# A fused language-model kernel: the tower's second layer norm folded into the next layer's mixing weights, rows gathered and turned as they are needed, filler rows sent by SP

## The chip, the cores and the metric

One NeuronCore of a Trainium2 chip runs the whole program in one launch. The metric is device microseconds from the first to the last instruction. The names of the engines: PE (TensorE, matrix products and transposes), DVE (VectorE), ACT (ScalarE), POOL (GpSimd) and SP (SyncE, which here only starts transfers).

## The reference, cut to what matters

Three parts follow one another on 4096 tokens of 256 features: a tower of six layers, an attention block, a mixture of experts. The change touches the tower alone (and one clearing of semaphores at the start of attention):

```python
x = emb_table[source]                                  # 4096 x 256
for i in range(6):
    heads = einsum('bld,hkd->blhk', x, Wq[i]).reshape(B, L, 256)
    z1 = heads @ Wo[i].T
    a1 = layernorm(z1 + x, ln1_w[i], ln1_b[i])
    h  = relu(a1 @ ff_w1[i].T + ff_b1[i])              # 1024 wide
    z2 = h @ ff_w2[i].T + ff_b2[i]
    x  = layernorm(z2 + a1, ln2_w[i], ln2_b[i])
```

All is float32. Products that need the accuracy are made in three passes: each operand is split into a high part (fp32r) and the rest, and high x high, high x low and low x high are summed in PSUM.

## The kernel before, in words

The tower works on 8 groups of 512 tokens (NG, G), and one group in one layer is a *slot*: 48 slots, group by group inside a layer. `Wq` and `Wo` of a layer are multiplied on the chip and the identity is added, so that `z1 + x` is one product, `x @ mix[l]`.

At the start, for each of the 8 groups: POOL gathers the embedding rows by four indirect transfers into `xn[g % 2]`; PE turns them (L302) into `ps_feat`; ACT copies them to `x32`, features on the partitions (L204); for the first six groups PE multiplies the two mixing matrices of layer g (L312) and DVE adds the identity (L439). DVE also splits the 8 pieces of the first layer's feed-forward weights (L429, L436). Only after all 8 groups does PE wait for `mix_ready` 6 and `x_ready` 8 and run `mixing(0)` and `forward(0, 0)`.

Then the slots run. In slot s PE issues, in this order: `mixing(s + 1)` (24 products of 256 columns into `ps_tok`, tokens on the partitions), `up(0)`, `up(1)`, then for m = 2 to 7 `up(m)` and `down(m - 2)` (6 products of 512 columns each); after m = 3 `forward(0, s + 1)`, which turns the first normalisation's rows back to features (8 transposes), after m = 5 `back(s - 1)`, which turns `u2` of the slot before to tokens; then `down(6)`, `forward(1, s - 1)` (8 transposes of the second normalisation) and `down(7)`.

DVE serves this in program order: `residual(s - 1)` (L490, `u2` = product + bias + `a32`), `statistics(0, s + 1)` (L460, L466, L469: mean and variance of the mixed rows, read from `ps_tok`), `low_hidden(0)` (L496, the low part of the hidden activations, one for each m), `reciprocal(0, s + 1)`, `low_hidden(1)` and `(2)`, `split_x(s + 2)` (L446 to L451), `low_hidden(3)`, `split_a`, `low_hidden(4)` and `(5)`, `statistics(1, s - 1)`, `low_hidden(6)`, `reciprocal(1, s - 1)`, one piece of the next layer's weights, `low_hidden(7)`. `down(m)` on PE waits for `low_hidden(m)`. ACT runs `hidden(m)` (L252, L253), the square roots (L208), `normalise` of both norms (L218, four instructions each, from `ps_tok`), `scale_first` (L228, weight and bias of the first norm) and `scale_second` (L239, of the second, which writes the next layer's `x32`). Before its first slot ACT also starts the transfers of the filler rows: one for the spare rows of the output and five of up to 910 KB for `rows_for`, which the expert stage needs much later (L261, L265).

PE is shared by everything, one queue in order. `slots` unrolls slots 0 and 1 and puts the rest into loops over pairs.

Of the kernel before, what the change touches and what calls it, by code (L numbers as in the profile page):

```python
# [44 lines left out]
def tower(nc, ctx, io, x32, rows_for, acc):  # L45
# [34 lines left out]
    rstd = [sb(f"t_rstd{i}", [P, GT]) for i in (1, 2)]  # L80
# [12 lines left out]
    qo_loaded = [sem(f"t_qo_loaded{i}") for i in range(2)]  # L93
# [17 lines left out]
    u2_ready = sem("t_u2_ready")  # L111
    stats_done = [sem(f"t_stats_done{i}") for i in (1, 2)]
# [6 lines left out]
    a32_ready = sem("t_a32_ready")  # L119
    a_hi_done = sem("t_a_hi_done")  # L120
# [7 lines left out]
    SLOTS = LAYERS * NG  # L128
    LN1_W, LN1_B, LN2_W, LN2_B, FF_B2 = (DC * i for i in range(5))

    def slots(eng, body):


        for b in range(2):
            body(b, 0, b, 0)
        with eng.Fori(1, NG // 2) as j:
            for b in range(2):
                body(j * 2 + b, 0, b, 0)
        with eng.Fori(0, NG // 2) as j:
            for b in range(2):  # L140
                body(j * 2 + (NG + b), 1, b, 1)
        with eng.Fori(1, LAYERS // 2) as pair:
            for par in range(2):
                with eng.Fori(0, NG // 2) as j:
                    for b in range(2):
                        body(pair * (2 * NG) + j * 2 + (par * NG + b), pair * 2 + par, b, par)
# [11 lines left out]
    @block.sync  # L158
    def _(sp):
        sp.dma_start(ids[:], io["ids"]).then_inc(ids_loaded, 16)  # L160
        sp.dma_start(vec[:], io["vec"]).then_inc(vec_loaded, 16)
        sp.dma_start(b1[:], io["b1"]).then_inc(vec_loaded, 16)


        for g in range(NG):
            if g < LAYERS:
                if g >= 2:
                    sp.wait_ge(mix_done, g - 1)
                sp.dma_start(a32[:, g % 2, :, :], io["wqo"][g]).then_inc(qo_loaded[g % 2], 16)
            if g >= 2:  # L170
                sp.wait_ge(w_split, g - 1)
            sp.dma_start(w_stage[:, g % 2, :], io["wf"][g]).then_inc(stage_loaded[g % 2], 16)
        with sp.Fori(0, SLOTS // 2) as i:
            for b in range(2):
                sp.wait_ge(w_split, i * 2 + (NG + b - 1))
                sp.dma_start(w_stage[:, b, :], io["wf"][(i * 2 + (NG + b)) % SLOTS]).then_inc(stage_loaded[b], 16)

    @block.gpsimd
    def _(pool):
# [6 lines left out]
        pool.memset(fill[:], 0.0).then_inc(fill_ready, 1)  # L186
        pool.wait_ge(fill_ready, 1)
        pool.iota(fill[:].bitcast(I32)[:, D:D + 1], pattern=[[0, 1]], base=N_TOK, channel_multiplier=1).then_inc(fill_ready, 1)

        pool.wait_ge(ids_ready, 1)  # L190
        for g in range(NG):
            if g >= 2:
                pool.wait_ge(rows_turned, g - 1)
            for t in range(GT):
                pool.indirect_dma_start(out=xn[g % 2][:, t, :], out_offset=None, in_=io["emb"],
                                        in_offset=bass.IndirectOffsetOnAxis(ap=idu[:, g * GT + t:g * GT + t + 1], axis=0),
                                        ).then_inc(rows_loaded[g % 2], 16)

    @block.scalar
    def _(act):  # L200
        act.wait_ge(vec_loaded, 32)
        for g in range(NG):
            act.wait_ge(rows_turned, g + 1)
            act.activation(x32[:, :, g * G:(g + 1) * G], ps_feat[:], ACT.Copy).then_inc(x_ready, 1)  # L204
# [5 lines left out]
        def normalise(n, k, first, last):  # L210
            if first == 0:
                act.wait_ge(nmr_done[n], k + 1)
                if not (isinstance(k, int) and k == 0):
                    act.wait_ge(fwd_done[n], k)
                elif n == 0:
                    act.wait_ge(rows_turned, NG)
            for t in range(first, last):
                ins = act.activation(xn[n][:, t, :], ps_tok[:, t, :], ACT.Identity,  # L218
                                     scale=rstd[n][:, t:t + 1], bias=nmr[n][:, t:t + 1])
            if last == GT:  # L220
                ins.then_inc(xn_ready[n], 1)
# [11 lines left out]
        def scale_second(k, l):  # L233
            count = held(act, k + 1)
            act.wait_ge(vec_loaded, 32)
            act.wait_ge(fwd_done[1], count)
            g = k % NG
# [4 lines left out]
            ins.then_inc(x_ready, 1)  # L242

        def hidden(s, l, m):
            before = m >= 2 or not (isinstance(s, int) and s == 0)
# [7 lines left out]
            act.activation(h_hi[:, m, :], ps_h[:, m % 2, :], ACT.Relu, bias=b1[:, l, m:m + 1]).then_inc(h_hi_ready, 1)  # L253

        root(0, 0)
        normalise(0, 0, 0, GT)
        act.wait_ge(mix_ready, LAYERS)
        scale_first(0, 0, 0)

        act.wait_ge(fill_ready, 2)  # L260
        act.dma_start(acc[N_TOK:, :], fill[:, 0:D]).then_inc(filled, 16)  # L261
        by_row = rows_for.rearrange("(e r) c -> r e c", e=E)
        for t in range(ET):
            n = P if t < ET - 1 else LAST_ROWS
            act.dma_start(by_row[t * P:t * P + n], fill[0:n, :].unsqueeze(1).to_broadcast([n, E, REC])).then_inc(filled, 16)  # L265

        def body(s, l, b, par):
            two = not (isinstance(s, int) and s == 0)
            l_next, l_prev = ((s + 1) // NG) % LAYERS, (s - 1) // NG
            hidden(s, l, 0)  # L270
            hidden(s, l, 1)
            root(0, s + 1)
            hidden(s, l, 2)
            normalise(0, s + 1, 0, GT)
            hidden(s, l, 3)
            scale_first(s + 1, l_next, 1 - b)
# [3 lines left out]
            if two:  # L280
                root(1, s - 1)
                normalise(1, s - 1, 0, GT)
            hidden(s, l, 7)
            if two:
                scale_second(s - 1, l_prev)
        slots(act, body)
        root(1, SLOTS - 1)
        normalise(1, SLOTS - 1, 0, GT)
        scale_second(SLOTS - 1, LAYERS - 1)
# [3 lines left out]
    def _(pe):  # L293
        pe.wait_ge(eye_ready, 2)
        ident_ap = eye[:, 0, 0:P]
        for g in range(NG):
            pe.wait_ge(rows_loaded[g % 2], 16 * GT * (g // 2 + 1))
            if g >= 1:
                pe.wait_ge(x_ready, g)
            for t in range(GT):  # L300
                for c in range(DC):
                    tr = pe.transpose(ps_feat[:, c, t * P:(t + 1) * P], xn[g % 2][:, t, c * P:(c + 1) * P], ident_ap)  # L302
            tr.then_inc(rows_turned, 1)
            if g >= LAYERS:
                continue

            pe.wait_ge(qo_loaded[g % 2], 16 * (g // 2 + 1))
            if g >= 2:
                pe.wait_ge(mix_ready, g - 1)
            for kc in range(DC):  # L310
                for hc in range(DC):
                    mm = pe.matmul(ps_h[:, g % 2, kc * D:(kc + 1) * D], a32[:, g % 2, 0, hc * D + kc * P:hc * D + (kc + 1) * P],  # L312
                                   a32[:, g % 2, 1, hc * D:(hc + 1) * D], start=(hc == 0), stop=(hc == DC - 1))
            mm.then_inc(mix_done, 1)

# [6 lines left out]
        def mixing(k):  # L322

            pe.wait_ge(x_split, k + 1)
            if isinstance(k, int) and k < 3:
                if k >= 1:
                    pe.wait_ge(xn_ready[0], k)
            else:
                pe.wait_ge(xn_ready[1], k - 2)
# [7 lines left out]
        def forward(n, k):  # L337

            pe.wait_ge(xn_ready[n], k + 1)
            for c in range(DC):  # L340
                for t in range(GT):
                    tr = pe.transpose(ps_feat[:, c, t * P:(t + 1) * P], xn[n][:, t, c * P:(c + 1) * P], ident_ap)
            tr.then_inc(fwd_done[n], 1)

        def back(k):
            pe.wait_ge(u2_ready, k + 1)
            pe.wait_ge(xn_ready[0], k + 3)
# [5 lines left out]
        def up(s, b, par, m):  # L353
            if m == 0:
                pe.wait_ge(a_split, s + 1)
            if not (isinstance(s, int) and s == 0 and m < 2):
# [6 lines left out]
        def down(s, par, k):  # L363
            if k == 0 and not (isinstance(s, int) and s == 0):
# [3 lines left out]
            for oc in range(DC):  # L368
                mm = passes(ps_y[:, oc, :], (w2(w_hi, par, k, oc), w2(w_lo, par, k, oc)),
                            (h_hi[:, k, :], h_lo[:, k, :]), k == 0, k == FC - 1)  # L370
# [8 lines left out]
        def body(s, l, b, par):  # L379
            two = not (isinstance(s, int) and s == 0)  # L380
            mixing(s + 1)
# [3 lines left out]
            for m in range(2, FC):  # L385
                up(s, b, par, m)
                down(s, par, m - 2)
                if m == 3:
                    if isinstance(s, int) and s < 2:
                        pe.wait_ge(a32_ready, s + 1)  # L390
                    else:
                        pe.wait_ge(x_ready, s + (NG - 1))
                    forward(0, s + 1)
                if m == 5 and two:
                    back(s - 1)
            down(s, par, FC - 2)
            if two:
                pe.wait_ge(a32_ready, s + 2)
# [1533 lines left out]
```

## Time and profile before

| | |
|---|---|
| three runs, us | 3195.32, 3198.9, 3201.23 (median 3198.9) |
| span of the profiled execution, us | 3198.2 |
| instructions | 58709 |
| busy over the span: PE, DVE, ACT, POOL | 91%, 57%, 50%, 14% |

The profile has one core and one execution; its span is the execution's own time from the first to the last instruction, with nothing outside it to be added. Matrix products are pipelined, so their durations overlap (512 columns: 0.39 us of duration, one every 0.23 us); for PE the starts are the better measure. In a row of the timeline a bracket holds the engine's idle time ahead of the instruction and what ended it.

### The profile page before, as it was taken

What the parts mean: (1) busy time and instruction counts of PE and PEld (TensorE: products, weight loads), DVE (VectorE), ACT (ScalarE), POOL (GpSimd) and SP (SyncE); (2) the same over time, 40 slices, a digit from 0 to 9 for tenths busy, and PEclk for the clock granted to TensorE, in tenths of its full rate; (3) what the DMA queues carried; (4) which work ended last, traced back from release to release, by engine and by line L of the source; (5) the groups of instructions that cost most, each with busy time, mean ns of one, the idle gap of its engine ahead of it and who ended that gap; (6) DMA issues with size and microseconds to landing.
All of it is one profiled execution on the core that took longest, in us unless ns stands there. A gap on an engine that the chain in (4) does not pass through costs nothing. (4 is left out here: it accounts for less than half of the span.)

```text
span 3198.2 us, 58709 instructions
## 1 busy us (share of the span) xinstructions
PE 2922.1 (91%) x21972; PEld 2542.4 (79%) x21972; DVE 1835.2 (57%) x3414; ACT 1595.6 (50%) x2709; POOL 441.6 (14%) x325
## 2 busy tenths in 40 slices
PE   4999999999999999986999977899996999999995
PEld 4888888888888888875778866787876888899995
DVE  3566666666665666655857664876756434444441
ACT  1556655665555565655455544445553333444442
POOL 4000000000000000001110100111113143243532
PEclk8999999999999999998999998999997899999998
DMA  7100000000000000000000000000002112233321
GB/s 160 45 7 10 10 10 10 10 7 10 10 10 10 10 10 7 10 5 13 9 16 7 15 7 8 9 15 9 7 15 86 35 35 38 73 74 83 86 69 19
DMA packets 54838, 86.19 MB, mean 27 GB/s; under 512 B 8839, under 2 KB 34670, under 8 KB 54728
## 3 DMA queue, kind: packets, MB, share of 16 engines
q1 hardware_dynamic: 32816, 62.31, 6.4%
q0 software_dynamic: 16560, 16.89, 3.9%
q10 hardware_dynamic: 5352, 5.46, 0.6%
q8 instruction: 77, 1.26, 0.2%
q14 instruction: 33, 0.27, 0.0%
HBM read 62.30 MB, written 27.62 MB: 28 GB/s over the span
## 5 line engine op out<-in xcount | busy, mean ns | idle before, releaser
L252 ACT ACTIVATE t_h<-t_ps_h,t_b 128x512 f32<-128x512 f32 x384 | 266.3, 693 | 418.0 <-issue 349.9
L496 DVE TENSOR_TENSOR t_h_lo<-t_h,t_h_hi 128x512 fp32r<-128x512 f32 x384 | 265.2, 691 | 246.2 <-ACT t_h_hi L253 246.2
L318 PE MATMUL t_ps_h<-t_a_hi,t_w_hi 128*128 128x512 f32 x768 | 313.9, 409 | 9.8 <-ACT t_h_hi L253 8.1
L318 PE MATMUL t_ps_y<-t_h_hi,t_w_hi 128*128 128x512 f32 x768 | 303.3, 395 | 5.0 <-DVE t_h_lo L496 3.3
L320 PE MATMUL t_ps_y<-t_h_hi,t_w_lo 128*128 128x512 f32 x768 | 301.3, 392 | 0.0
L319 PE MATMUL t_ps_h<-t_a_lo,t_w_hi 128*128 128x512 f32 x768 | 300.9, 392 | 0.0
L320 PE MATMUL t_ps_h<-t_a_hi,t_w_lo 128*128 128x512 f32 x768 | 300.3, 391 | 0.0
L319 PE MATMUL t_ps_y<-t_h_lo,t_w_hi 128*128 128x512 f32 x768 | 299.6, 390 | 0.0
L1597 PE MATMUL e_ps<-e_f_hi,e_w_hi 128*128 (+2 forms) x704 | 258.9, 368 | 25.4 <-DVE e_f_lo L1727 25.4
L253 ACT ACTIVATE t_h_hi<-t_ps_h,t_b 128x512 fp32r<-128x512 f32 x384 | 265.0, 690 | 0.0
L1599 PE MATMUL e_ps<-e_f_hi,e_w_lo 128*128 (+2 forms) x704 | 255.1, 362 | 0.0
L1598 PE MATMUL e_ps<-e_f_lo,e_w_hi 128*128 (+2 forms) x704 | 254.6, 362 | 0.0
L218 ACT ACTIVATE t_xn<-t_ps_tok,t_nmr,t_rstd 128x256 f32<-128x256 f32 x388 | 187.4, 570 | 47.6 <-DVE t_nmr L475 47.6
L716 POOL MEMSET a_ident<- 128x128 f32 x1 | 0.2, 204 | 1386.7 <-POOLq L1846 1386.7
L318 PEld LDWEIGHTS t_ps_h<-t_a_hi,t_w_hi 128*128 128x128 f32 x768 | 144.9, 189 | 53.9 <-ACT t_h_hi L253 30.1
L910 PE MATMUL a_ring<-a_y_hi,a_w_hi 128*128 128x512 f32 x384 | 160.4, 418 | 29.6 <-ACT a_q_t L796 14.7
L1168 DVE STREAM_TRANSPOSE a_p_diag<-a_scratch 32x1024 f32<-32x1024 f32 (+1 forms) x160 | 180.7, 1130 | 10.0 <-PE a_quad L1032 7.2
L460 DVE BATCH_NORM_STATS2 t_stats<-t_ps_tok 128x6 f32<-128x256 f32 x388 | 138.3, 419 | 77.7 <-PE t_ps_tok L320 69.1
L318 PEld LDWEIGHTS t_ps_y<-t_h_hi,t_w_hi 128*128 128x128 f32 x768 | 144.4, 188 | 43.3 <-issue 14.7
L320 PEld LDWEIGHTS t_ps_h<-t_a_hi,t_w_lo 128*128 128x128 f32 x768 | 144.5, 188 | 31.0
L1597 PE MATMUL e_ps<-e_w_hi,e_g_hi 128*128 128x256 f32 x592 | 166.3, 281 | 2.8 <-ACT e_g_hi L1545 1.9
L320 PEld LDWEIGHTS t_ps_y<-t_h_hi,t_w_lo 128*128 128x128 f32 x768 | 144.4, 188 | 30.4
(252 smaller groups left out, 6893.0 us busy)
## 6 DMA issues: line engine op xcount, KB each, us to landing
e_w_stage<-in_we SPq DMA_DIRECT2D x64, 384.0 KB, 3.1
t_w_stage<-in_wf SPq DMA_DIRECT2D x56, 256.0 KB, 2.6
a_w_stage<-in_wa SPq DMA_DIRECT2D x17, 512.0 KB, 3.5
rows_for<-t_fill ACTq DMA_DIRECT2D x5, 910.0 KB
e_xr<-rows_for SPq DMA_DIRECT2D x7, 650.0 KB
out<-e_ht SPq DMA_DIRECT2D x8, 512.0 KB, 3.2
out<-e_yo POOLq DMA_DIRECT2D x8, 512.0 KB
t_a<-in_wqo SPq DMA_DIRECT2D x6, 512.0 KB, 5.6
```

What stands on the lines that cost most here:

```text
L218: ins = act.activation(xn[n][:, t, :], ps_tok[:, t, :], ACT.Identity, scale=rstd[n][:, t:t + 1], bias=nmr[n][:, t:t + 1])
L252: act.activation(h32[:, m % 2, :], ps_h[:, m % 2, :], ACT.Relu, bias=b1[:, l, m:m + 1])
L253: act.activation(h_hi[:, m, :], ps_h[:, m % 2, :], ACT.Relu, bias=b1[:, l, m:m + 1]).then_inc(h_hi_ready, 1)
L318: pe.matmul(out, lhs[0], rhs[0], start=start, stop=False)
L319: pe.matmul(out, lhs[0], rhs[1], start=False, stop=False)
L320: return pe.matmul(out, lhs[1], rhs[0], start=False, stop=stop)
L496: dve.tensor_tensor(h_lo[:, m, :], h32[:, m % 2, :], h_hi[:, m, :].bitcast(F32), ALU.subtract).then_inc(h_lo_ready, 1)
L910: pe.matmul(out, lhs[0], rhs[0], start=start, stop=False)
L1168: ins = dve.transpose(p_diag[rows, u % 2, 0:2 * T * BLOCKS[local], rows], scratch[rows, u % 2, 0:2 * T * W].rearrange("p (n k) -> p n k", ...
L1597: pe.matmul(out, lhs[0], rhs[0], start=start, stop=False, skip_group_check=check)
L1598: pe.matmul(out, lhs[0], rhs[1], start=False, stop=False, skip_group_check=check)
L1599: return pe.matmul(out, lhs[1], rhs[0], start=False, stop=stop, skip_group_check=check)
```

## The change

- **Second norm folded.** In layers 0 to 4 the second norm's rows are no longer normalised, turned and scaled. `u2` itself is kept: POOL copies it into `x32` (`keep`). Mean, weight and bias go into the next layer's mixing matrix: `mix[l]` becomes `diag(ln2_w) (Wq Wo + I)` less its column mean, and `mix_c[l]` is the bias times that matrix. What is left is a factor for each token, the reciprocal of its standard deviation (`r_all`), which DVE applies to the mixed rows together with `mix_c`: `scaled_z`, four `scalar_tensor_tensor` instructions of 256 columns, from `ps_tok` into `z` in SBUF. The first norm's statistics and `normalise_first` then read `z`. The last layer keeps the old way (`normalise_last`, `forward_last`, `scale_last`).
- **Mixing matrices made on the way.** Layer 0's is made at the start. Those of layers 1 to 5 are made in slots 0 to 4: PE `multiply_mix` (4 products of 256 columns) after m = 2 and `average_mix` (4 more) after m = 4, DVE `raw_mix` and `centred_mix`.
- **Own rows only.** Slot 0 starts after two groups have been turned; groups 2 to 7 are turned one by one (group 2 ahead of slot 0, groups 3 to 7 in slots 0 to 4, at m = 6), and `read_rows` copies each to `x32`. The 8 weight pieces of layer 0 stand between DVE's first steps. In slots 0 to 7 `back` moves from m = 5 to m = 7, and the second norm's statistics to the slot's end.
- **Filler rows by SP**, after the loads of layer 1's weights, and no longer by ACT ahead of slot 0.
- `h_hi` and `h_lo` become rings of 4 in place of 8. Slots 0 to 7 are unrolled, so are the first two and the last two slots of the last layer. In slot 47 there is no mixing and no first norm for a slot that does not exist. The weights of the first layer are no longer loaded once more during the last.

```diff
+        def scaled_z(k, l):
+
+            dve.wait_ge(z_done, k + 1)
+            if in_first(k, NG - 1):
+                dve.wait_ge(fill_ready, 3)
+            else:
+                dve.wait_ge(rstd_done[1], k - (NG - 1))
+            if not is_at(k, 0):
+                dve.wait_ge(fwd_done[0], k)
+            at = (k % NG) * GT
+            for t in range(GT):
+                ins = dve.scalar_tensor_tensor(out=z[:, t, :], in0=ps_tok[:, t, :], scalar=r_all[:, bass.ds(at + t, 1)],
+                                               in1=mix_c[:, l, :], op0=ALU.mult, op1=ALU.add)
+            ins.then_inc(z_ready, 1)
...
-                dve.wait_ge(z_done, k + 1)
+                dve.wait_ge(z_ready, k + 1)
...
-                ins = dve.bn_stats(stats[n][:, t, :], ps_tok[:, t, :])
+                ins = dve.bn_stats(stats[n][:, t, :], z[:, t, :] if n == 0 else ps_tok[:, t, :])
...
+        def keep(k, g):
+            count = held(pool, k + 1)
+            pool.wait_ge(eye_ready, 2)
+            pool.wait_ge(u2_ready, count)
+            pool.tensor_copy(x32[:, :, bass.ds(g * G, G)], u2[:]).then_inc(u2_kept, 1)
...
+        def raw_mix(l):
+
+            dve.wait_ge(mix_done, l + 1)
+            dve.tensor_tensor(mix_raw[:], ps_tok[:, 0:DC, :], eye[:], ALU.add).then_inc(mix_raw_done, 1)
+            for kc in range(DC):
+                dve.tensor_copy(b_wide[:, kc, :], vec[:, l - 1, LN2_B + kc:LN2_B + kc + 1].to_broadcast([P, P]))
+            dve.wait_ge(mix_raw_done, l)
+            for kc in range(DC):
+                ins = dve.tensor_scalar(mix_w[:, kc, :], mix_raw[:, kc, :], vec[:, l - 1, LN2_W + kc:LN2_W + kc + 1], None, ALU.mult)
+            ins.then_inc(mix_w_ready, 1)
+
+        def centred_mix(l):
+
+            dve.wait_ge(mix_mean_done, l)
+            dve.wait_ge(mix_w_ready, l)
+            for kc in range(DC):
+                dve.tensor_tensor(mix[:, l, kc * D:(kc + 1) * D], mix_w[:, kc, :], ps_tok[:, 2, :], ALU.subtract)
+            dve.tensor_copy(mix_c[:, l, :], ps_tok[:, 3, :]).then_inc(mix_ready, 1)
...
+        def average_mix(l):
+
+            pe.wait_ge(mix_w_ready, l)
+            pe.wait_ge(fill_ready, 3)
+            for kc in range(DC):
+                pe.matmul(ps_tok[:, 2, :], part_n[:], mix_w[:, kc, :], start=(kc == 0), stop=(kc == DC - 1))
+            for kc in range(DC):
+                mm = pe.matmul(ps_tok[:, 3, :], b_wide[:, kc, :], mix_raw[:, kc, :], start=(kc == 0), stop=(kc == DC - 1))
+            mm.then_inc(mix_mean_done, 1)
...
-        pe.wait_ge(mix_ready, LAYERS)
-        mixing(0)
-        pe.wait_ge(x_ready, NG)
-        forward(0, 0)
...
+        turn_rows(0)
+        multiply_mix(0)
+        turn_rows(1)
+        mixing(0, False)
+        pe.wait_ge(rows_read, 2)
+        forward_first(0)
+        turn_rows(2)
...
-                if m == 5 and two:
+                if m == 2 and in_first(s, LAYERS - 2):
+                    multiply_mix(s + 1)
+                if m == 4 and in_first(s, LAYERS - 2):
+                    average_mix(s + 1)
...
+                if m == 6 and in_first(s, NG - 4):
+                    turn_rows(s + 3)
+                if m == (7 if early else 5) and two:
                     back(s - 1)
             down(s, par, FC - 2)
-            if two:
-                pe.wait_ge(a32_ready, s + 2)
-                forward(1, s - 1)
+            if last:
...
+                forward_last(s - 1)
             down(s, par, FC - 1)
...
+        piece(0, 0, 0, 0)
+        dve.wait_ge(mix_done, 1)
...
+        piece(1, 0, 1, 1)
+        piece(2, 0, 0, 2)
         split_x(0)
+        piece(3, 0, 1, 3)
+        scaled_z(0, 0)
         statistics(0, 0)
-        reciprocal(0, 0)
+        piece(4, 0, 0, 4)
+        reciprocal_first(0)
+        piece(5, 0, 1, 5)
         split_x(1)
         split_a(0, 0)
+        piece(6, 0, 0, 6)
+        piece(7, 0, 1, 7)
...
-        act.dma_start(acc[N_TOK:, :], fill[:, 0:D]).then_inc(filled, 16)
...
+        sp.dma_start(acc[N_TOK:, :], fill[:, 0:D]).then_inc(filled, 16)
```

## Rows read from the trace of the kernel before

**Rows 1.** The page, part 1: busy time, share and instructions by engine.
```profile
PE 2922.1 (91%) x21972; PEld 2542.4 (79%) x21972; DVE 1835.2 (57%) x3414; ACT 1595.6 (50%) x2709; POOL 441.6 (14%) x325
```

**Rows 2.** Windows: stretch, length, busy us (instructions) by engine, clock, DMA share, GB/s.
```profile
40.00:60.00 20.00, 8.24 (x41) 6.89 (x40) 7.55 (x14) 2.99 (x3) 6.62 (x7) 0.73 0.79 139
600.00:1000.00 400.00, 396.73 (x2046) 331.96 (x2045) 245.03 (x603) 236.05 (x428) 0.00 (x0) 1.00 0.03 9
```

**Rows 3.** Timeline of the start, slots 0 and 1: start us, us, what.
```profile
16.49 0.69 DVE L439 TENSOR_TENSOR t_mix<-t_ps_h,t_eye 128x512 f32<-128x512 f32 x1 [8.37 <-PE t_ps_h L312]
...
51.15 0.43 DVE L429 CAST t_w_hi<-t_w_stage 128x512 fp32r<-128x512 f32 x1 [2.27 <-DMA t_w_stage<-in_wf]
...
54.56 0.68 DVE L451 TENSOR_TENSOR t_mix_lo<-t_mix,t_mix_hi 128x512 fp32r<-128x512 f32 x1
...
58.67 0.56 PE L318 MATMUL t_ps_tok<-t_mix_hi,t_x_hi 128*128 128x256 f32 x1
...
70.13 0.56 PE L318 MATMUL t_ps_tok<-t_mix_hi,t_x_hi 128*128 128x256 f32 x1
...
71.55 9.86 ACTq L265 DMA_DIRECT2D rows_for<-t_fill  x5
...
82.82 0.79 PE L318 MATMUL t_ps_h<-t_a_hi,t_w_hi 128*128 128x512 f32 x1 [5.53 <-ACT t_h_hi L253]
...
104.75 0.28 PE L318 MATMUL t_ps_tok<-t_mix_hi,t_x_hi 128*128 128x256 f32 x1
```

**Rows 4.** Timeline of the start, a product of two mixing matrices.
```profile
38.61 1.89 PE L312 MATMUL t_ps_h<-t_a 128*128 128x256 f32 x8
```

**Rows 5.** Timeline of PE in later slots.
```profile
216.81 0.28 PE L318 MATMUL t_ps_tok<-t_mix_hi,t_x_hi 128*128 128x256 f32 x1
...
719.48 1.04 PE L342 MATMUL t_ps_feat<-t_eye,t_xn 128*128 128x128 f32 x8
720.72 0.47 PE L318 MATMUL t_ps_y<-t_h_hi,t_w_hi 128*128 128x512 f32 x1 [0.21 <-DVE t_h_lo L496]
...
722.19 0.28 PE L318 MATMUL t_ps_tok<-t_mix_hi,t_x_hi 128*128 128x256 f32 x1
...
724.94 0.28 PE L320 MATMUL t_ps_tok<-t_mix_hi,t_x_lo 128*128 128x256 f32 x1
...
729.52 0.39 PE L318 MATMUL t_ps_y<-t_h_hi,t_w_hi 128*128 128x512 f32 x1
...
747.65 1.04 PE L342 MATMUL t_ps_feat<-t_eye,t_xn 128*128 128x128 f32 x8
748.73 0.47 PE L318 MATMUL t_ps_y<-t_h_hi,t_w_hi 128*128 128x512 f32 x1
...
1341.26 0.28 PE L318 MATMUL t_ps_tok<-t_mix_hi,t_x_hi 128*128 128x256 f32 x1
```

**Rows 6.** Timeline of DVE from the end of one slot into the next.
```profile
719.88 0.69 DVE L496 TENSOR_TENSOR t_h_lo<-t_h,t_h_hi 128x512 fp32r<-128x512 f32 x1 [1.82 <-ACT t_h_hi L253]
722.58 1.41 DVE L490 SCALAR_TENSOR_TENSOR t_u<-t_ps_y,t_vec,t_a 128x512 f32<-128x512 f32 x2 [2.00 <-PE t_ps_y L320]
725.26 1.43 DVE L460 BATCH_NORM_STATS2 t_stats<-t_ps_tok 128x6 f32<-128x256 f32 x4 [1.28 <-PE t_ps_tok L320]
...
727.21 0.17 DVE L469 TENSOR_SCALAR t_ve<-t_mv 128x4 f32<-128x4 f32 x1
```

**Rows 7.** Timeline of ACT at the same place.
```profile
720.91 1.45 ACT L239 ACTIVATE x<-t_ps_feat,t_vec 128x512 f32 x2 [1.06 <-PE t_ps_feat L342]
```

**Rows 8.** Groups of DVE by form: count, busy us, mean ns, idle before.
```profile
L1756 DVE SCALAR_TENSOR_TENSOR e_lg<-e_hot,e_lg 128x256 f32<-128x256 f32 x1 | 0.4, 426 | 0.0
```

**Rows 9.** Groups of POOL by form.
```profile
L757 POOL COPY a_v_by_t<-a_v_t 128x2048 f32<-128x2048 f32 x12 | 46.2, 3846 | 429.8 <-ACT a_v_t L802 429.8
```

**Rows 10.** Timeline of POOL and DVE at the start of attention.
```profile
1438.11 7.49 POOL L721 MEMSET a_p_diag<- 128x4096 f32 x2
...
1442.43 3.19 DVE L1098 TENSOR_SCALAR a_q_t<-a_q_t 128x4 f32<-128x4 f32 x1
```

More of the change, by code:

```diff
@@ L184, in _, with gather @@
                            pattern=[[-P, DC], [1, D]], channel_multiplier=-1).then_inc(eye_ready, 1)
[L186 to L191, printed above, removed]
+        def gather(g):
             if g >= 2:
@@ L208, in root, with normalise_first, normalise_last @@
             act.activation(std[n][:], var_eps[n][:], ACT.Sqrt).then_inc(std_done[n], 1)
[L210 to L221, printed above, removed]
+        def normalise_first(k):
+            act.wait_ge(nmr_done[0], k + 1)
+            for t in range(GT):
+                ins = act.activation(z[:, t, :], z[:, t, :], ACT.Identity, scale=rstd[:, t:t + 1], bias=nmr[0][:, t:t + 1])
+            ins.then_inc(xn_ready[0], 1)
+        def normalise_last(k):
+            count = held(act, k - (LAST - 1))
+            act.wait_ge(vec_loaded, 32)
+            act.wait_ge(nmr_done[1], count)
+            if not is_at(k, LAST):
+                before = held(act, k - LAST)
+                act.wait_ge(fwd_done[1], before)
+            for t in range(GT):
+                at = (k % NG) * GT + t
+                ins = act.activation(xn2[:, t, :], ps_tok[:, t, :], ACT.Identity,
+                                     scale=r_all[:, bass.ds(at, 1)], bias=nmr[1][:, t:t + 1])
+            ins.then_inc(xn_ready[1], 1)
         def scale_first(k, l, b):
@@ L279, in body @@
             hidden(s, l, 6)
-            if two:
+            early = in_first(s, NG - 1)
+            if two and not early:
                 root(1, s - 1)
-                normalise(1, s - 1, 0, GT)
+            if last:
+                normalise_last(s - 1)
             hidden(s, l, 7)
-            if two:
-                scale_second(s - 1, l_prev)
+            if last:
+                scale_last(s - 1)
+            if in_first(s, NG - 4):
+                read_rows(s + 3)
+            if two and early:
+                root(1, s - 1)
         slots(act, body)
         root(1, SLOTS - 1)
-        normalise(1, SLOTS - 1, 0, GT)
-        scale_second(SLOTS - 1, LAYERS - 1)
+        normalise_last(SLOTS - 1)
+        scale_last(SLOTS - 1)
         act.wait_ge(filled, 16 * (1 + ET))
@@ L363, in down @@
         def down(s, par, k):
[L364 removed]
+            if k == 0 and not is_at(s, 0):
                 pe.wait_ge(u2_ready, s)
@@ L507, in body @@
             if two:
-                residual(s - 1, 1 - b, (s - 1) // NG)
-            statistics(0, s + 1)
+                residual(s - 1, 1 - b, (s - 1) // NG, last)
+            if goes_on(s):
+                scaled_z(s + 1, (s + 1) // NG)
+                statistics(0, s + 1)
             low_hidden(s, 0)
-            reciprocal(0, s + 1)
+            if goes_on(s):
+                reciprocal_first(s + 1)
             low_hidden(s, 1)
             low_hidden(s, 2)
-            split_x(s + 2)
+            if in_first(s, LAYERS - 2):
+                raw_mix(s + 1)
@@ L515, in body @@
+            if goes_on(s, 2):
+                split_x(s + 2)
             low_hidden(s, 3)
-            split_a(s + 1, 1 - b)
+            if goes_on(s):
+                split_a(s + 1, 1 - b)
             low_hidden(s, 4)
+            if in_first(s, LAYERS - 2):
+                centred_mix(s + 1)
             low_hidden(s, 5)
-            if two:
+            if two and not early:
                 statistics(1, s - 1)
             low_hidden(s, 6)
-            if two:
-                reciprocal(1, s - 1)
@@ L525, in body @@
-            piece(s, b, par)
+            if two and not early:
+                reciprocal_second(s - 1, last)
+            if not is_at(l, LAYERS - 1):
+                piece(s + NG, 1 - par, b, s % NG)
             low_hidden(s, 7)
-        def piece(s, b, par):
-            g = s % NG
-            n = s + NG
-            dve.wait_ge(stage_loaded[b], (n // 2) * 16 + 16)
-            dve.tensor_copy(w_hi[1 - par][:, g, :], w_stage[:, b, :]).then_inc(hi_written, 1)
-            dve.wait_ge(hi_written, n + 1)
-            dve.tensor_tensor(w_lo[1 - par][:, g, :], w_stage[:, b, :], w_hi[1 - par][:, g, :].bitcast(F32),
-                              ALU.subtract).then_inc(w_split, 1)
+            if two and early:
+                statistics(1, s - 1)
+                reciprocal_second(s - 1, last)
@@ L537, in _ @@
         slots(dve, body)
-        residual(SLOTS - 1, 1, LAYERS - 1)
+        residual(SLOTS - 1, 1, LAYERS - 1, True)
         statistics(1, SLOTS - 1)
-        reciprocal(1, SLOTS - 1)
+        reciprocal_second(SLOTS - 1, True)
+    return range(vec_loaded.num, filled.num + 1)
 HEADS = 16
```

326 lines of the change are left out of this document (211 added, 115 removed).

## The prediction

> **What bounds the kernel now.** I read the page first. PE is busy for 91% of the span, no other engine above 57% [rows 1], so PE's queue is the suspect, but a share over three different stages proves little. The windows separate the tower. From 600 to 1000 us PE is busy for 396.7 of 400 us at the full clock; from 40 to 60 us only for 8.2 of 20 [rows 2]. So the tower has two regimes, and the change has a part in each: a start in which PE waits for a chain of other engines, and steady slots in which every microsecond taken from PE's queue is a microsecond of the end, as long as no wait takes its place.
>
> The timeline gives the sizes. 40 slots lie between the mixings at 216.81 and 1341.26: 28.11 us each [rows 5]. Slot 0 begins with its mixing at 70.13 and slot 1 at 104.75 [rows 3]: 34.6 us for a slot that has neither the second norm's transposes nor `back`. What the reader is to see there is the 5.53 us gap at 82.82: `up(2)` waits for ACT's hidden activations, and ACT had been issuing filler transfers since 71.55, for 9.86 us [rows 3].
>
> **The change part by part.**
>
> *A. The start.* Before, mixing(1), the first instruction of slot 0, starts at 70.13. After, its chain is this. DVE adds the identity to the first mixing matrix until 17.18 (16.49 + 0.69, rows 3): the gather of group 0 and the product in front of it keep their order, so I keep the time. Then DVE has piece(1), piece(2), split_x(0). One piece and one split_x took from 51.15 to 55.24, 4.1 us [rows 3]; another piece is 0.43 + 0.68, so 5.2, and the split is ready at 22.4. From mixing(0) to mixing(1) it took 11.46 us before (58.67 to 70.13, rows 3): product, statistics, root, normalise, transposes. After, the same stretch also holds scaled_z (1.6, below), piece(4) ahead of the reciprocal (1.1), and, since turn_rows(2) stands ahead of mixing(1) and waits for `a32`, scale_first (0.4 of lag and 1.45, the like instruction of rows 7) and 8 transposes (1.04 at full clock in rows 5, about 2 at half). That is 18.0, so mixing(1) starts at 22.4 + 18.0, about 40.5 to 41. DVE's pieces 5, 6 and 7, split_x(1) and split_a end some 2 us later, which mixing(1) covers. The clock is low in such a start (0.73 from 40 to 60 us [rows 2]; a first mixing product took 0.56 us at 70.13 and 0.28 in a later slot [rows 3, 5]), and I leave slot 0 one slow mixing, 1.4 us. Slot 0 is then 28.11 − 1.26 (B) − 0.9 (`back`) + 1.4 = 27.4, without the filler's gap, because SP is held by those transfers and not ACT. Slot 1 starts at 68.4 in place of 104.75: **−36**. Bounds: the loads of pieces 3 to 7 each wait for a split, and row 51.15 shows DVE held 2.3 us by one; three such make −29. A chain 4 us shorter, with one slow transposition and the lags saved, makes −40.
>
> *B. The second norm's transposes.* In slots 1 to 40 `forward(1)` goes. It cost from 719.48 to 720.72 in one slot and from 747.65 to 748.73 in the next [rows 5]: 1.24 and 1.08, of which some is a wait for `low_hidden(7)`, late because ACT normalised first (it ended at 720.57, PE went on 0.15 later [rows 5, 6]). The first product behind a gap takes 0.1 more. Together 1.26 a slot; with ACT's four normalise instructions gone the wait goes with it. 40 × 1.26 = **−50**; if the wait stays, 40 × 0.9 = −36.
>
> *C. A new wait at down(0).* scaled_z is put between mixing and statistics on DVE, and `low_hidden(0)` is queued behind them; PE's down(0) waits for that. In a steady slot the last mixing product ends at 725.22 and down(0) starts at 729.52: 4.30 us of room [rows 5]. Statistics start at 725.26, 0.04 after the product; their last instruction starts at 727.21, and an instruction behind it can start 0.12 later, so 2.07 from the first; `low_hidden` takes 0.69 and PE follows 0.15 later [rows 5, 6]. That leaves 4.30 − 2.07 − 0.69 − 0.15 − 0.05 = 1.34 us for scaled_z and its own lag. Its four instructions: no row has this form. Four reads of 256 columns from PSUM took 1.43 as statistics [rows 6]; one scalar_tensor_tensor of 256 columns in SBUF took 0.426 [rows 8], four are 1.70 without overlap; 512 columns from PSUM took 1.41 for two [rows 6]. I take 1.6. The lag: statistics wait for one semaphore, 0.04; `residual`, with two waits and an address worked out from the loop, started at 722.58, and the product it waits for, which starts one step of 0.23 ahead of 722.19 and lasts 0.39, ended at 722.35, so 0.23; `scale_second`, with two such addresses, 0.39 after the transposes (720.52 to 720.91) [rows 5 to 7]. scaled_z has three waits and two such addresses: 0.39 in the 36 slots inside loops, 0.1 in the 11 unrolled ones. So PE waits 1.6 + 0.39 − 1.34 = 0.65, and 0.09 for the first product behind a gap: 0.74 × 36 + 0.45 × 11 = **+32**. Bounds 0.15 and 1.0 a slot: +7 and +47. Behind the late `low_hidden(0)` stand reciprocal and `low_hidden(1)`; the normalise they feed has a `down` and an `up` to spare, so nothing further moves.
>
> The Trainium skill's VectorE: DVE Perf Modes (the TRN2 errata) gives an SBUF source 62 cycles less of fixed cost than a PSUM source; by it statistics read from `z` would end sooner and the sum would be an estimated 3 us smaller. No row has statistics of an SBUF source.
>
> *D. Work moved into slots 0 to 4.* A product of two mixing matrices takes 1.89 us at full clock [rows 4]; multiply_mix and average_mix have as many columns each: 5 × 3.8 = 19. Before, they hid under the gathers. Five turn_rows at 0.9 are 4.5. **+23**; between +19 (overlaps) and +29 (DVE late for average_mix by 1 us a slot). DVE's own mixing steps, some 3.5 us a slot, fit: it is busy for 245 of 400 us [rows 2].
>
> *E. The end.* Slot 47 loses a mixing (722.19 to 725.06, 2.87) and 0.9 of transposes [rows 5]: **−4**.
>
> *Nothing for the rest.* POOL was idle in the tower [rows 2] and has 26 us for each copy until the next `residual`. ACT loses work. The filler transfers of SP delay only loads that are due eight slots later. The ring of 4 asks for no wait: an `up` already stands behind the `down` that frees its place.
>
> Sum: −36 − 50 + 32 + 23 − 4 = −35. The profiled execution's span is 3198.2, the median 3198.9; 3198.2 − 35 = 3163, **3163**.
>
> **The rivals.**
>
> *C is hidden.* If the register work runs ahead and scaled_z takes 1.43, C is +7 to +15 and the time 3138 to 3146. For it: the sequencer often runs ahead of DVE. Against: at this place DVE has nothing to run behind; it stands idle for 1.28 us ahead of the statistics [rows 6].
>
> *The start gives less.* With −29 for A and +29 for D the time is 3176; PE's clock, low after each gap, could add a few.
>
> *DVE is held by POOL's copy, and the kernel is slower.* `keep` starts with `u2`, at 724.0, right ahead of scaled_z. A DVE instruction of 4 columns took 3.19 us while POOL was in a memset [rows 10], 0.17 elsewhere [rows 6]: the two engines can hold each other. POOL's copy of 2048 columns took 3.85 us [rows 9], so 1024 are about 1.9 and end at 726.0, 0.4 us into scaled_z: 47 × 0.4 = +19, 3182. It decides when copy and hold cost DVE 0.75 us a slot beyond my C (35/47); scaled_z at twice its time (+1.6) would give 3163 + 75 = 3238. Against it: the 3.19 us instruction read and wrote SBUF alone, scaled_z reads PSUM. The Trainium skill's GPSIMD Engine Reference (Specifications) has contention only for DVE instructions with two SBUF inputs or in a two-port mode; by that rule, which rows 10 do not contradict, scaled_z is not held and this adds nothing.
>
> *It cancels out.* C at 1.0 and D, A at their dear ends: −29 − 50 + 47 + 29 − 4 = −7, within 0.2% with a little more.
>
> **How the numbers follow.** Likeliest, as summed, 3150 to 3174: 0.55. C hidden: 0.2. The start gives less, or POOL costs the 0.4 (3174 to 3192): 0.14. Cancelled (3192 to 3205): 0.06. Slower: 0.05. A measurement of this kernel tells about 0.2%, 6.4 us, from no change. Faster by more than that: 0.55 + 0.2 + 0.14 = 0.89. The range 3137 to 3190 leaves out 0.06 and 0.05 above and a little below.
>
> **What would show it.** A: mixing(1) at about 41 us, no gap at up(2). B: down(7) right behind down(6). C: a gap of 0.5 to 0.8 us ahead of down(0), released by `low_hidden`. A slot of 28.11 − 1.26 + 0.74, 27.6 us. D: slots 0 to 4 longer than slots 5 and 6 by 4 to 5. The prediction is wrong if down(0) waits over 1.5 us, if mixing(1) starts after 50, or if POOL's copies lie over stretched DVE instructions.

## The result and the profile after

The changed kernel takes 3159.86 us (median of 4 runs, 3153.24 to 3164.92) beside 3197.77 for the kernel before on the same chip: a ratio of 0.9877, 95% interval 0.9865 to 0.9889, faster by 38 us. The forecast was 3163, with a range of 3137 to 3190. The profiled execution after has a span of 3155.2 us.

The page, part 1, of the changed kernel (it answers to [rows 1]): busy time, share and instructions.

```profile
PE 2893.9 (92%) x21660; PEld 2507.3 (79%) x21660; DVE 1889.3 (60%) x3560; ACT 1470.1 (47%) x2462; POOL 485.2 (15%) x368
```

PE is still the engine that sets the end; it has 28 us less to do. DVE has 54 us more and ACT 125 us less: the second norm's work has gone from ACT to DVE. Whether that costs anything isn't seen in these totals but in the windows and in the order of a slot.

The windows of the changed kernel, same stretches as [rows 2] (length, busy PE, PEld, DVE, ACT, POOL, then the clock, DMA share, GB/s).

```profile
40.00:60.00 20.00, 19.77 (x96) 16.75 (x95) 15.53 (x38) 10.83 (x18) 3.78 (x4) 0.91 0.32 80
600.00:1000.00 400.00, 392.48 (x1983) 325.84 (x1982) 265.37 (x649) 193.81 (x343) 15.29 (x15) 1.00 0.03 10
```

The start shows the gain: from 40 to 60 us PE is busy for 19.77 us, where it was for 8.24. The steady stretch shows a loss: 392.48 of 400 in place of 396.73. PE now waits for something in every slot.

PE's timeline of the start, of the changed kernel (answers to [rows 3]): start, us, what, and the idle time before.

```profile
22.91 0.48 PE L407 MATMUL t_ps_tok<-t_mix_hi,t_x_hi 128*128 128x256 f32 x1 [4.81 <-DVE t_mix_lo L583]
...
34.96 1.94 PE L434 MATMUL t_ps_feat<-t_eye,t_z 128*128 128x128 f32 x8 [7.42 <-ACT t_z L278]
38.59 1.94 PE L381 MATMUL t_ps_feat<-t_eye,t_xn 128*128 128x128 f32 x8 [1.69 <-ACT t_a L299]
40.18 0.56 PE L407 MATMUL t_ps_tok<-t_mix_hi,t_x_hi 128*128 128x256 f32 x1
...
72.48 0.28 PE L407 MATMUL t_ps_tok<-t_mix_hi,t_x_hi 128*128 128x256 f32 x1
...
198.77 0.28 PE L407 MATMUL t_ps_tok<-t_mix_hi,t_x_hi 128*128 128x256 f32 x1
...
280.31 0.28 PE L407 MATMUL t_ps_tok<-t_mix_hi,t_x_hi 128*128 128x256 f32 x1
```

Mixing(1), the first instruction of slot 0, starts at 40.18, 30 us earlier than before. The chain in front of it is the one the prediction wrote down: product, statistics and normalise, eight transposes, scale_first, then group 2's transposes. At `up(2)` of slot 0 no gap is left. The three rows after it are the starts of slots 1, 5 and 8.

One steady slot, PE (the wait, and the first and last mixing products) and then DVE of the changed kernel (answers to [rows 5, 6]).

```profile
721.51 0.28 PE L407 MATMUL t_ps_tok<-t_mix_hi,t_x_hi 128*128 128x256 f32 x1
...
724.26 0.28 PE L409 MATMUL t_ps_tok<-t_mix_hi,t_x_lo 128*128 128x256 f32 x1
...
729.66 0.47 PE L407 MATMUL t_ps_y<-t_h_hi,t_w_hi 128*128 128x512 f32 x1 [0.54 <-DVE t_h_lo L657]
...
749.27 0.28 PE L407 MATMUL t_ps_tok<-t_mix_hi,t_x_hi 128*128 128x256 f32 x1
```

```profile
725.09 1.66 DVE L597 SCALAR_TENSOR_TENSOR t_z<-t_ps_tok,t_r_all,t_mix_c 128x256 f32<-128x256 f32 x4 [1.62 <-PE t_ps_tok L409]
726.78 1.41 DVE L607 BATCH_NORM_STATS2 t_stats<-t_z 128x6 f32<-128x256 f32 x4
728.29 0.38 DVE L613 BATCH_NORM_AGGREGATE t_mv<-t_stats 128x2 f32<-128x6 f32 x4
728.71 0.17 DVE L616 TENSOR_SCALAR t_ve<-t_mv 128x4 f32<-128x4 f32 x1
728.82 0.69 DVE L657 TENSOR_TENSOR t_h_lo<-t_h,t_h_hi 128x512 fp32r<-128x512 f32 x1
```

The reader is to see the wait of term C as it was forecast: down(0) at 729.66 stood idle for 0.54 us, released by `low_hidden` (0.15 behind the end of its 0.69 us), and `low_hidden` starts at once behind the last instruction of the statistics. DVE is not short of time: it idled for 1.62 us right ahead of scaled_z. Its *order* makes PE wait. The last mixing product ends at 724.54 and scaled_z starts 0.55 us later; in the next slot, whose last product ends at 752.30, it starts at 752.51, 0.21 later. In the slots that are unrolled it starts 0.04 later; slot 5, where that product ends at 201.80, is shown first, then the slot at 752:

```profile
201.52 0.28 PE L409 MATMUL t_ps_tok<-t_mix_hi,t_x_lo 128*128 128x256 f32 x1
752.02 0.28 PE L409 MATMUL t_ps_tok<-t_mix_hi,t_x_lo 128*128 128x256 f32 x1
```

```profile
201.84 1.66 DVE L597 SCALAR_TENSOR_TENSOR t_z<-t_ps_tok,t_r_all,t_mix_c 128x256 f32<-128x256 f32 x4 [1.46 <-PE t_ps_tok L409]
752.51 1.66 DVE L597 SCALAR_TENSOR_TENSOR t_z<-t_ps_tok,t_r_all,t_mix_c 128x256 f32<-128x256 f32 x4 [1.45 <-PE t_ps_tok L409]
```

The mixings lie 27.41 and 27.76 us apart in turn in slots 8 to 39 (27.58 in the mean; 27.6 was forecast), 27.18 in slots 5 to 7, 31.57 in slots 1 to 4, and 28.5 to 29.1 in the last layer.

### The profile page after: what moved, and what is told of

Same layout as the page of the kernel before. It is cut to its first block and busy times, and to the rows that moved or that the text cites. A ratio compares the mean times of both kernels' runs of the same rounds, so it can differ in the third digit from the quotient of the medians.

```text
span 3155.2 us, 57657 instructions
## 1 busy us (share of the span) xinstructions
PE 2893.9 (92%) x21660; PEld 2507.3 (79%) x21660; DVE 1889.3 (60%) x3560; ACT 1470.1 (47%) x2462; POOL 485.2 (15%) x368
## 5 line engine op out<-in xcount | busy, mean ns | idle before, releaser
L255 POOL COPY x<-t_u 128x1024 f32<-128x1024 f32 x40 | 41.7, 1042 | 994.9 <-DVE t_u L650 994.9
L1213 PE MATMUL a_quad<-a_p_diag,a_v_tok 128*64 128x128 f32 x2048 | 140.3, 282 | 31.2 <-DVE a_p_diag L1349 31.2
L1213 PEld LDWEIGHTS a_quad<-a_p_diag,a_v_tok 128*64 128x64 f32 x2048 | 132.0, 141 | 44.0 <-issue 44.0
```

The costliest lines, as they stand in the source:

```text
L1213: mm = pe.matmul(quad[r * DH:(r + 1) * DH, tile // GT, (tile % GT) * P:(tile % GT + 1) * P], values[local][w][:, tile, r * DH:(r + 1) * DH ...
```

## The experiments

All ask one kind of question: how large is each term of the sum, and why? Their common yardstick is the changed kernel once more, 3163.91 us (ratio 0.9883, 0.9860 to 0.9906). It, `lag`, `low_first` and `both` ran on one chip and the other four on a second one; the kernel before took 3200.3 us beside the first and 3200.4 beside the second.

**The changed kernel again.** 

> The changed kernel itself, as a yardstick beside the runs of this call: 3160 us, within 6. All theories say the same.

 It gave the yardstick above; mixing(1) at 41.63 and slots of 27.45 and 27.80 in turn. The same kernel took 3159.86 in the first measurement, so differences of up to 5 us between kernels are not read below.

**lag: the slot's factors and bias row are copied to fixed places before the wait.**

```
+            dve.tensor_copy(r_now[:], r_all[:, bass.ds(at, GT)])
+            dve.tensor_copy(c_now[:], mix_c[:, l, :]).then_inc(now_ready, 1)
...
+            dve.wait_ge(z_done, count)
...
-                ins = dve.scalar_tensor_tensor(out=z[:, t, :], in0=ps_tok[:, t, :], scalar=r_all[:, bass.ds(at + t, 1)],
-                                               in1=mix_c[:, l, :], op0=ALU.mult, op1=ALU.add)
+                ins = dve.scalar_tensor_tensor(out=z[:, t, :], in0=ps_tok[:, t, :], scalar=r_now[:, t:t + 1],
+                                               in1=c_now[:], op0=ALU.mult, op1=ALU.add)
```

> The factors and the bias row of a slot are copied to fixed places before the wait for the mixing, so that scaled_z needs no address worked out behind that wait. Theory 1 (the lag of 0.20 and 0.54 us between the mixing's last product and scaled_z in the loops is register work on DVE's sequencer): the lag falls to about 0.05, the slots in the loops from 27.41 and 27.76 to about 27.25, 18 x 0.16 + 18 x 0.5 = 12 us less, 3148. Theory 2 (the lag comes from elsewhere, a semaphore's way or POOL's copy holding DVE): the slots stay at 27.4 and 27.8, 3160.

 Measured: 3153.82 us (3149.01 to 3158.44), ratio 0.9850 (0.9824 to 0.9876), 10 us less than the yardstick. The two waits of a loop's pair of slots, PE's timeline of this kernel:

```profile
725.05 0.47 PE L410 MATMUL t_ps_y<-t_h_hi,t_w_hi 128*128 128x512 f32 x1 [0.20 <-DVE t_h_lo L664]
...
752.36 0.47 PE L410 MATMUL t_ps_y<-t_h_hi,t_w_hi 128*128 128x512 f32 x1 [0.23 <-DVE t_h_lo L664]
```

The slots are now alike (27.3 us each, where they were 27.41 and 27.76), and DVE does two instructions more per slot. Only what lies between the wait for the mixing and the first instruction got shorter: scaled_z's lag is 0.12 us in nearly every slot of the loops, where it was 0.21 and 0.55 (0.21 once, in the first of the two slots shown). So the lag is that, and not scaled_z itself, which still takes 1.66. The edit moves two more waits ahead along with the addresses, and so can't tell the two apart. The unrolled slots of the changed kernel can: they have three waits as well (in slots 7, 40, 41 and 46 the same three) with fixed addresses and counts, and a lag of 0.04 to 0.05. What costs is what the loop has to work out. Starts of attention and of mixing(1) put the gain at 7 to 10 us.

**low_first: `low_hidden(0)` is put between the statistics' reads and their aggregation.**

```
-                statistics(0, s + 1)
-            low_hidden(s, 0)
+                statistics(0, s + 1, lambda: low_hidden(s, 0))
```

(`statistics` calls it behind its four bn_stats.) 

> low_hidden(0) is moved on DVE in front of the first norm's aggregation, behind its four statistics instructions. Theory 1 (PE's wait at down(0) is DVE's queue: scaled_z, statistics, aggregation, then low_hidden(0)): low_hidden(0) comes 0.6 us earlier, the wait goes except for some 0.1 in every second slot, 11 x 0.37 + 18 x 0.57 + 18 x 0.72 = 27 us less, 3133. Theory 2 (the wait moves: the square root on ACT stands ahead of hidden(2), comes 0.7 us later and delays what follows): at most 10 us less, 3150, with a new gap of PE behind up(3) or forward_first.

 Measured: 3130.70 us (3127.86 to 3132.43), ratio 0.9780 (0.9756 to 0.9803), 33 us less than the yardstick, and 70 less than before. Groups of PE from 400 to 1000 us, the products of `down` by their first pass, first of the changed kernel and then of this one (count, busy us and mean ns, idle before them and what ended it):

```profile
L407 PE MATMUL t_ps_y<-t_h_hi,t_w_hi 128*128 128x512 f32 x350 | 137.9, 394 | 8.9 <-DVE t_h_lo L657 8.9
```

```profile
L407 PE MATMUL t_ps_y<-t_h_hi,t_w_hi 128*128 128x512 f32 x357 | 139.7, 391 | 0.0
```

In a stretch of some 22 slots the wait on `low_hidden` falls from 8.9 us to nothing; the loop's slots are 26.81 and 27.01, by the starts of three mixings of this kernel:

```profile
734.77 0.28 PE L407 MATMUL t_ps_tok<-t_mix_hi,t_x_hi 128*128 128x256 f32 x1
...
761.58 0.28 PE L407 MATMUL t_ps_tok<-t_mix_hi,t_x_hi 128*128 128x256 f32 x1
...
788.58 0.28 PE L407 MATMUL t_ps_tok<-t_mix_hi,t_x_hi 128*128 128x256 f32 x1
```

The 8.9 us are 0.41 a slot, the slots shorten by 0.67: a row's idle time begins only when the product before has ended, 0.16 after the next one could have started (0.39 of duration, one every 0.23), and the first product behind a wait takes some 0.1 more. No gap comes up elsewhere in its place, as theory 2 expected it to. Not one instruction was removed. DVE's timeline in this kernel shows how: the short instruction that PE waits for no longer stands behind the aggregation.

```profile
739.70 1.41 DVE L607 BATCH_NORM_STATS2 t_stats<-t_z 128x6 f32<-128x256 f32 x4
741.03 0.67 DVE L659 TENSOR_TENSOR t_h_lo<-t_h,t_h_hi 128x512 fp32r<-128x512 f32 x1
741.62 0.37 DVE L615 BATCH_NORM_AGGREGATE t_mv<-t_stats 128x2 f32<-128x6 f32 x4
```

**both: the two edits together.** 

> The two edits together. Theory 1: both shorten one and the same queue ahead of low_hidden(0), and the wait at down(0) can't fall below nothing: 11 x 0.37 + 36 x 0.7 = 29 us less, 3131, hardly better than low_first alone. A rival in which the two act on different waits: the gains add up, 3121.

 Measured: 3133.19 us (3128.45 to 3134.33), ratio 0.9783 (0.9759 to 0.9807). Nothing is added by `lag` where the order already hides it: the two edits attack one wait, and the intervals of both kernels overlap.

**dummy: eight transposes are put back ahead of down(7) in slots 5 to 40.**

```
+            elif not in_first(s, 4):
+                pe.wait_ge(a32_ready, s + 2)
+                for c in range(DC):
+                    for t in range(GT):
+                        pe.transpose(ps_feat[:, c, t * P:(t + 1) * P], z[:, t, c * P:(c + 1) * P], ident_ap)
```

> In slots 5 to 40 eight transposes of z are put back ahead of down(7), into the accumulator that the second norm's transposes used; nothing reads them, the output is unchanged. Theory 1 (each PE instruction taken from a steady slot is a saving of the end, and what is left of term B without the wait is 0.9 us a slot): 36 x 0.88 = +32 us, 3192 to 3196, the loop's slots 28.4 to 28.6 us. Theory 2 (PE has slack in a slot, so that the saving came from the wait for low_hidden and the ACT work only): +5 us or less.

 Measured: 3193.51 us (3190.09 to 3196.08), ratio 0.9977 (0.9968 to 0.9987): 30 us above the yardstick. The slots in the loop are 28.38 and 28.70 in turn, 0.96 and 0.92 more in the mean than in the two executions of the changed kernel, so 0.94. Over 36 slots that is 34, and attention starts 33 us later (1433.85, beside 1398.64 and 1402.57 in the two executions of the changed kernel). PE's timeline of this kernel ahead of one down(7):

```profile
709.56 1.04 PE L524 MATMUL t_ps_feat<-t_eye,t_z 128*128 128x128 f32 x8
710.35 0.47 PE L407 MATMUL t_ps_y<-t_h_hi,t_w_hi 128*128 128x512 f32 x1
```

Transposes that nobody reads, and whose wait is long over, cost each slot the 0.79 us from their start to the next product's, the slower product behind them, and a little more. So PE's queue has no slack, and term B is a saving of PE's time first.

**keep3: POOL copies u2 three times, one copy behind the other.**

```
+            for i in range(2):
+                pool.tensor_copy(x32[:, :, bass.ds(g * G, G)], u2[:]).then_inc(spared, 1)
+                done = held(pool, k * 2 + (i + 1))
+                pool.wait_ge(eye_ready, 2)
+                pool.wait_ge(spared, done)
```

> POOL copies u2 into the stream three times in place of once, each copy behind the one before, so that POOL copies from about 723.6 to 727 of a slot, all through scaled_z and most of the statistics. Theory 1 (scaled_z reads PSUM and is not held by POOL's copy): 0, the time stays at 3160 to 3164, scaled_z's four instructions at 1.66 us. Theory 2 (DVE is held while POOL copies; the rival of the prediction did not show only because one copy of 1.04 us ends before scaled_z starts): scaled_z or the statistics 0.5 to 1 us longer in 40 slots, +20 to +40 us.

 Measured: 3159.15 us (3157.41 to 3160.47), ratio 0.9874 (0.9857 to 0.9891): 5 us below the yardstick and within 1 us of the first measurement of the changed kernel, so no difference. Timelines of POOL and of DVE in one slot of this kernel:

```profile
725.32 2.22 POOL L257 COPY x<-t_u 128x1024 f32<-128x1024 f32 x2 [24.22 <-DVE t_u L656]
727.67 1.04 POOL L261 COPY x<-t_u 128x1024 f32<-128x1024 f32 x1
```

```profile
726.80 1.66 DVE L603 SCALAR_TENSOR_TENSOR t_z<-t_ps_tok,t_r_all,t_mix_c 128x256 f32<-128x256 f32 x4 [1.61 <-PE t_ps_tok L415]
```

Now the copies cover scaled_z from its start to its end (726.80 to 728.46, the last copy to 728.71, with 0.13 between two copies), which they never did in the changed kernel, and it still takes 1.66 us. DVE isn't held here by POOL. The Trainium skill's GPSIMD Engine Reference (Specifications), by which only DVE instructions with two SBUF inputs or in a two-port mode contend with POOL, agrees with this number: scaled_z has one of its inputs in PSUM.

**filler_act: the filler transfers go from SP back to ACT, ahead of its slot 0.** The transfers of the diff move from SP's stream to ACT's: one for the spare rows of the output and six for `rows_for` (five of 910 KB and a smaller one; the description of the kernel before counts five). 

> The five filler transfers are issued by ACT again, right before its slot 0, in place of SP. Theory 1 (they cost the start): ACT is held by them for about 10 us (9.86 us of issue in rows 3), up(2) of slot 0 waits about 5 us for its hidden activations and the products behind the gap run at the low clock for a while; the time rises by 5 to 8 us, from about 3162 to 3167 to 3170. Theory 2 (the transfers are covered either way, since ACT has a slot's slack): no gap at up(2), the time stays within 2 us of the changed kernel.

 Measured: 3175.23 us (3169.42 to 3180.06), ratio 0.9919 (0.9897 to 0.9942), 11 us above the yardstick. Timelines of ACT and of PE of this kernel:

```profile
41.70 15.43 ACTq L332 DMA_DIRECT2D rows_for<-t_fill  x6
57.23 0.69 ACT L317 ACTIVATE t_h<-t_ps_h,t_b 128x512 f32<-128x512 f32 x1 [14.95 <-issue]
```

```profile
58.55 0.79 PE L407 MATMUL t_ps_h<-t_a_hi,t_w_hi 128*128 128x512 f32 x1 [10.21 <-ACT t_h_hi L318]
```

Theory 1's place was right and its size too small: the issue of the six held ACT for 15.43 us, where before five of them took the 9.86 of [rows 3] and all six 10.34 (from 71.07), so that PE waited for 10.21, and its granted clock from 40 to 60 us was 0.67 (0.91 in the changed kernel). Slot 0 takes 43.54 us in place of 32.30. What made the issue longer here wasn't tried; one thing that differs is that a group of rows is gathered from 41 us on, while before the last gather was issued by 50.3, well ahead of the transfers. On SP the same transfers are issued from 221.95 to 232.67, and slots 5 and 6, which lie there, are not longer than slot 7.

**all_rows: all eight groups are gathered and turned ahead of slot 0, as before.**

```
-                        pe.wait_ge(rows_read, min(s + 3, NG))
+                        pe.wait_ge(rows_read, NG)
...
-                if m == 6 and in_first(s, NG - 4):
-                    turn_rows(s + 3)
```

> All eight groups of rows are gathered and turned ahead of slot 0, as in the kernel before; the rest of the change stays. Theory 1 (waiting for the slot's own rows is what makes the start 30 us shorter): groups 4 to 7 follow each other at about 5 to 6 us, group 7 is turned at about 67 us, mixing(1) starts at 66 to 70 in place of 40 to 41.6; the turns taken out of slots 0 to 4 give back 4.5 us; 3180 to 3188. Theory 2 (the earlier start comes from the order of the pieces of weights, the split and the shorter chain, and the rows are only a part): mixing(1) by 55, 3170 or less.

 Measured: 3180.47 us (3179.08 to 3183.15), ratio 0.9938 (0.9921 to 0.9955), 17 us above the yardstick. PE's timeline ahead of mixing(1), of this kernel:

```profile
42.59 1.94 PE L378 MATMUL t_ps_feat<-t_eye,t_land 128*128 128x128 f32 x8 [1.21 <-ACT x L267]
50.06 1.97 PE L378 MATMUL t_ps_feat<-t_eye,t_xn 128*128 128x128 f32 x8 [5.53 <-DMA t_xn<-in_emb,t_idu]
55.85 1.97 PE L378 MATMUL t_ps_feat<-t_eye,t_land 128*128 128x128 f32 x8 [3.82 <-DMA t_land<-in_emb,t_idu]
60.89 1.97 PE L378 MATMUL t_ps_feat<-t_eye,t_xn 128*128 128x128 f32 x8 [3.07 <-DMA t_xn<-in_emb,t_idu]
65.96 1.97 PE L378 MATMUL t_ps_feat<-t_eye,t_land 128*128 128x128 f32 x8 [3.11 <-DMA t_land<-in_emb,t_idu]
```

Each turn now waits for a gather, and mixing(1) starts at 67.58. The slots get shorter by what left them: slots 1 to 4 take 30.67 us in place of 31.57, slot 0 31.01 in place of 32.30. So of the 27.4 us at mixing(1) 4.9 come back and some 22 remain in this trace; the medians say 17 against the yardstick and 21 against the first measurement.

## Why the prediction was right

The time came out 3 us from the forecast, and the terms can be set beside it one by one.

**A, −36.** Slot 1 starts at 72.48 where it was 104.75: −32.3, in which slot 0 carries its share of D (4.4) and of C (0.4). So A is −37; in the second execution of the changed kernel, where slot 1 starts at 74.07, it is −35.5. `all_rows` shows that 27 of the 30 us by which mixing(1) came earlier belong to the wait for the slot's own rows, and `filler_act` that the filler's place is worth a gap as well. The chain of 18.0 us that I summed from single rows took 17.3 (22.91 to 40.18).

**B, −50.** The two parts stand apart now. PE's own eight transposes cost 0.94 a slot (`dummy`). In `low_first`, where C's wait is gone, the slots are 26.91 in the mean beside 28.11 before, so that the whole of B is 1.20 a slot where 1.26 was taken: −48. The rest, 0.26, is put down to the wait for `low_hidden(7)`: from the first transpose to down(7) it was 1.24 and 1.08 us before [rows 5], and it is 0.79 in `dummy`, where the same eight transposes stand without that wait. That the wait went because of ACT's second normalisation is read from the order of the rows; no run puts that work back alone.

**C, +32.** This is the term that could have carried the result either way, and it is there nearly in full: undoing it by order alone gives 33 us in the whole time, and 28 to 30.5 from mixing(1) to the start of attention. By slots, 0.67 in the loop (27.58 − 26.91) against 0.74, and 0.38 in slots 5 to 7 (27.18 − 26.80) against 0.45. The input for the lag was right only in the mean, and that by luck: the 0.39 taken from [rows 5 to 7] is 0.21 in one slot of a loop's pair and 0.55 in the other, and the 0.1 of the unrolled slots is 0.04. scaled_z's 1.6 is 1.66. That the lag is work of the loop is shown by `lag` and the unrolled slots together; that it differs between the two slots of a pair was seen, and its cause in the instruction stream wasn't separated further. The rival "C is hidden" is out: down(0) waits in each slot of the loop, and DVE idles ahead of scaled_z.

**D, +23.** Slots 1 to 4 take 4.39 us more than slots 5 to 7 (31.57 − 27.18); five such are +22. `all_rows` splits it: 0.90 a slot for the turns, 3.5 for the two products, which were taken as 3.8.

**E, −4.** From the start of slot 46 to the first instruction behind the tower it was 67.72 us (1369.27 to 1436.99) and is 64.41 (1334.23 to 1398.64): −3.3, with 0.3 of C in slot 46 (64.07 in `low_first`), so −3.7. No run takes this term apart. One small thing wasn't in the sum: the last layer's slots, which keep `forward_last`, are 28.1 to 28.4 in `low_first`, where they were 28.01 and 28.29 before, 0.7 us in all.

**The sum.** −37 − 48 + 30 + 22 − 4 + 1 = −36. C stands here with the 30 that the starts of attention show: 1398.64 and 1402.57 in the two executions of the changed kernel, 1370.71 in `low_first`, 1436.99 before. Those are −38 and −34 for the tower as a whole, and the rest of the program varies by a few us from run to run. The rows are those of POOL's first instruction there: before, the two executions of the changed kernel, `low_first`.

```profile
1436.99 0.20 POOL L716 MEMSET a_ident<- 128x128 f32 x1 [1386.66 <-POOLq L1846]
1398.64 0.20 POOL L897 MEMSET a_ident<- 128x128 f32 x1 [233.15 <-POOLq L2027]
1402.57 0.20 POOL L897 MEMSET a_ident<- 128x128 f32 x1 [233.42 <-POOLq L2027]
1370.71 0.20 POOL L900 MEMSET a_ident<- 128x128 f32 x1 [229.44 <-POOLq L2030]
```

**The rival of POOL's copy** went wrong in its first step already. The copy was estimated at 1.9 us from the v copy of [rows 9]; it takes half as much, and is over ahead of scaled_z. The page, part 5, of the changed kernel:

```profile
L255 POOL COPY x<-t_u 128x1024 f32<-128x1024 f32 x40 | 41.7, 1042 | 994.9 <-DVE t_u L650 994.9
```

In the slot shown above it starts at 723.60 and ends at 724.64, 0.45 us before scaled_z. In every slot the copy is over at least 0.26 us before scaled_z starts. So the changed kernel itself could not tell whether the engines hold each other; `keep3` could.

**Statistics read from SBUF** gave nothing that can be measured. Groups of DVE by form, the whole of the changed kernel: statistics from PSUM and statistics from SBUF, the same shape.

```profile
L607 DVE BATCH_NORM_STATS2 t_stats<-t_ps_tok 128x6 f32<-128x256 f32 x192 | 68.3, 418 | 9.1 <-PE t_ps_tok L454 7.4
L607 DVE BATCH_NORM_STATS2 t_stats<-t_z 128x6 f32<-128x256 f32 x192 | 67.5, 414 | 1.6
```

The mean is 414 ns from SBUF and 418 from PSUM. The Trainium skill's VectorE: DVE Perf Modes (the TRN2 errata) has fixed costs of 58 and 120 cycles for the two, 62 between them; where the page and this measurement differ, the measurement decides, and the estimated 3 us were not there.

## What to carry to other kernels

Where an engine at 91% of the span has one order to follow, a saving in its queue is real (0.94 us a slot for transposes that did nothing), but look at once at what the other engines' order does to it: an addition to DVE ahead of a 0.69 us instruction that PE waits for gave back 30 of 85 us, with DVE 60% busy. Find the instruction that the bounding engine waits for and put it in front of everything that is not needed yet; here that was one line, worth 33 us, and it makes the best version measured, 3130.70 us. And in a loop, count what a wait leaves to be worked out behind it: reading through addresses of the loop's counter ahead of the wait was worth 7 to 10 us, and nothing that can be measured once the order covered it.

## What the runs showed of the hardware

An instruction in a loop whose operands are addressed by the loop's counter, behind several waits, started 0.21 or 0.55 us after what it waited for, by its place in the loop's body. The same instruction with the same waits in unrolled code (slots 7, 40, 41 and 46) started after 0.04 to 0.05, and in the loop after 0.12 with its operands copied to fixed places ahead of the wait (`lag`). Statistics with one wait took 0.04 [rows 5, 6].

A POOL copy of 1024 columns from SBUF to SBUF took 1.04 us, and one of 2048 columns 3.85 [rows 9]. The larger one also reorders its columns, which the smaller does not; no run tells columns and order apart, and the estimate of 1.9 from the larger one was nearly twice what it took.

Six DMA issues on ACT took 15.43 us at 41.70, while a group of rows was gathered; six took 10.34 from 71.07 on before (five of them are the 9.86 of [rows 3]), and six 10.25 on SP at 222.42. A price for issuing holds for the traffic in which it was measured.
